# Gate and up products of a two-level block scheme: sums accumulated in PSUM chains, the operand sums moved between GpSimd and DVE

### What does this kernel compute?

```python
xf = x.astype(jnp.float32) / 128.0
gate = jnp.einsum('bsh,ih->bsi', xf, w_gate)      # (2048 x 1024) by (1024 x 2752)
up = jnp.einsum('bsh,ih->bsi', xf, w_up)
inter = jax.nn.silu(gate) * up
inter_q = jnp.trunc(jnp.clip(inter * 128.0, -128.0, 127.0)).astype(jnp.int8)
down = jnp.einsum('bsi,hi->bsh', inter_q.astype(jnp.float32), w_down)
out = jnp.trunc(jnp.clip(down * 128.0, -128.0, 127.0)).astype(jnp.int8)
```

### Which lines change?

The seven products of a pair are taken in another order and accumulate in PSUM: b11, t2, t3 and t4 in one chain, t1 and b22 in a second place, b21 in a third. Between links of the chain ACT copies the partial result out (after b11, after t1, after t2); DVE has three sums a pair where it had five. GpSimd makes four weight sums a pair with four operations (five before), and the token sums go to DVE. The mask of the truncation is written in BF16 to a buffer of its own. At the start of a chunk the products b11 and b21 of the first pair stand before the wait for the previous chunk's half, and the loads and casts follow that order. The diff, cut to its core (GpSimd's make_sums had the same lines with gpsimd in place of vector):

```diff
-W_OPS = ("b11", "t3", "t2", "t1", "b21", "t4", "b22")
-X_OPS = ("a11", "s3", "s2", "s1", "a12", "a22", "s4")
-X_ORDER = ("a11", "a12", "s3", "a22", "s2", "s1", "s4")
+W_OPS = ("b11", "t1", "t2", "b22", "t3", "b21", "t4")
+X_OPS = ("a11", "s1", "s2", "s4", "s3", "a12", "a22")
+FIRST_OPS = ("b11", "b21", "t1", "t2", "b22", "t3", "t4")
+X_ORDER = ("a11", "a12", "s3", "a22", "s1", "s2", "s4")
 MADE_X = ("s2", "s3", "s4", "s1")
 OPS = len(W_OPS)
-T_STEPS = 5
-T_MADE = {"t3": 1, "t2": 3, "t1": 4, "t4": 5}
+T_ORDER = ("t1", "t2", "t3", "t4")
 W_SEQ = 1 + PAIRS * OPS
-SUM_STEPS = 5
+COPIES = 3
+COPY_SEQ = 1 + PAIRS * COPIES
...
-        lower, upper = (bank[2], bank[3]) if par == 0 else (bank[0], bank[1])
-        p1, p6, p7, p5 = lower[:, 0:HT], lower[:, HT:FCH], upper[:, 0:HT], upper[:, HT:FCH]
-        return {"b11": p1, "b21": p1, "t2": p6, "t3": p7, "t4": p7, "t1": p5, "b22": p5}
+        up, over = (bank[2], bank[1][:, HT:FCH]) if par == 0 else (bank[0], bank[1][:, 0:HT])
+        chain, second = up[:, 0:HT], up[:, HT:FCH]
+        return {"b11": chain, "t2": chain, "t3": chain, "t4": chain, "t1": second, "b22": second, "b21": over}
...
-        def make_t(chunk, p):
+        def make_t(chunk, p, name):
             n, par, h = p
-            made = (n + chunk * PAIRS) * T_STEPS
-            begin = isinstance(n, int) and n == 0
-            b11, b12, b21, b22 = (raw_block(par, name) for name in ("b11", "b12", "b21", "b22"))
-            pool.wait_ge(pair_in[par], pair_in_count(chunk, par, h))
-            if begin and chunk == 0:
-                pool.wait_ge(proj_done[1], per_u)
-            elif begin:
-                pool.wait_ge(piece_done[0], chunk * KT)
+            b11, b12, b21, b22 = (raw_block(par, block) for block in ("b11", "b12", "b21", "b22"))
+            if name == "t1":
+                pool.wait_ge(pair_in[par], pair_in_count(chunk, par, h))
+            if isinstance(n, int) and n == 0:
+                if name == "t3":
+                    pool.wait_ge(rest_multiplied, 3 * (chunk + 1))
+                elif chunk == 0:
+                    pool.wait_ge(proj_done[1], per_u)
+                else:
+                    pool.wait_ge(piece_done[1], chunk * KT)
+            elif name == "t2":
+                pool.wait_ge(t_made, t_count(chunk, n - 1, "t4"))
+                pool.wait_ge(w_ready, split_count(chunk, n - 1, "t2"))
             else:
-                pool.wait_ge(multiplied, product_count(chunk, n - 1, "t3"))
-            nc.gpsimd.tensor_tensor(t_raw["t3"], b12, b22, ALU.subtract).then_inc(t_made, 1)
-            if begin and chunk > 0:
-                pool.wait_ge(y_stored[0], 16 * HK * chunk)
-            elif not begin:
-                pool.wait_ge(w_ready, split_count(chunk, n - 1, "t2"))
-            if not begin:
-                pool.wait_ge(t_made, made + 1)
-            nc.gpsimd.tensor_tensor(t_raw["t2"], b22, b12, ALU.subtract).then_inc(t_made, 1)
-            pool.wait_ge(t_made, made + 2)
-            nc.gpsimd.tensor_tensor(t_raw["t2"], t_raw["t2"], b11, ALU.add).then_inc(t_made, 1)
-            if not begin:
-                pool.wait_ge(multiplied, product_count(chunk, n - 1, "t1"))
-            nc.gpsimd.tensor_tensor(t_raw["t1"], b12, b11, ALU.subtract).then_inc(t_made, 1)
-            if begin and chunk > 0:
-                pool.wait_ge(piece_done[1], chunk * KT)
-            elif not begin:
-                pool.wait_ge(multiplied, product_count(chunk, n - 1, "t4"))
-            pool.wait_ge(t_made, made + 3)
-            nc.gpsimd.tensor_tensor(t_raw["t4"], b21, t_raw["t2"], ALU.subtract).then_inc(t_made, 1)
+                pool.wait_ge(multiplied, product_count(chunk, n - 1, name))
+            if name == "t2":
+                pool.wait_ge(t_made, t_count(chunk, n, "t1"))
+            elif name == "t4":
+                pool.wait_ge(t_made, t_count(chunk, n, "t2"))
+            one, other = {"t1": (b12, b11), "t2": (b22, t_raw["t1"]), "t3": (b12, b22), "t4": (b21, t_raw["t2"])}[name]
+            nc.gpsimd.tensor_tensor(t_raw[name], one, other, ALU.subtract).then_inc(t_made, 1)
+        def make_all(chunk, p):
+            for name in T_ORDER:
+                make_t(chunk, p, name)
...
-        def copy_p1(chunk, p):
+        def copy_first(chunk, p):
             n, par, h = p
             act.wait_ge(multiplied, product_count(chunk, n, "b11"))
             act.wait_ge(summed, sum_count(chunk, n, 0))
-            nc.scalar.copy(first_sum, product_ps(par)["b11"]).then_inc(p1_copied, 1)
...
+        def copy_second(chunk, p):
+            n, par, h = p
+            act.wait_ge(multiplied, product_count(chunk, n, "t1"))
+            if isinstance(n, int) and n == 0:
+                act.wait_ge(silu_ready, place(chunk, 0) * 2)
+            else:
+                act.wait_ge(product, place(chunk, n))
+            nc.scalar.copy(both_up[:, 1, :], product_ps(par)["t1"]).then_inc(copied, 1)
+        def copy_sum(chunk, p):
+            n, par, h = p
+            act.wait_ge(multiplied, product_count(chunk, n, "t2"))
+            nc.scalar.copy(both_up[:, 0, :], product_ps(par)["t2"]).then_inc(copied, 1)
...
         def silu_first(chunk, p):
             n, par, h = p
-            act.wait_ge(multiplied, product_count(chunk, n, "b21"))
-            nc.scalar.activation(val[:, 0:HT], product_ps(par)["b21"], ACT.Silu, scale=1.0 / 128.0
-                                 ).then_inc(silu_ready, 1)
+            act.wait_ge(summed, sum_count(chunk, n, 3))
+            nc.scalar.activation(val[:, 0:HT], val[:, 0:HT], ACT.Silu, scale=1.0 / 128.0).then_inc(silu_ready, 1)
         def silu_second(chunk, p):
             n, par, h = p
-            act.wait_ge(summed, sum_count(chunk, n, 4))
-            nc.scalar.activation(val[:, HT:FCH], val[:, HT:FCH], ACT.Silu, scale=1.0 / 128.0).then_inc(silu_ready, 1)
+            act.wait_ge(multiplied, product_count(chunk, n, "t4"))
+            nc.scalar.activation(val[:, HT:FCH], product_ps(par)["t4"], ACT.Silu, scale=1.0 / 128.0
+                                 ).then_inc(silu_ready, 1)
...
-        def section(chunk, p, before, rows, after):
-            cast_w(chunk, p, "b22")
-            take_signs(before, rows)
-            copy_p1(chunk, p)
-            for name in ("b11", "t3", "t2", "t1"):
+        def section(chunk, p, rows, after):
+            copy_first(chunk, p)
+            take_signs(place(chunk, p[0]), rows)
+            copy_second(chunk, p)
+            cast_w(chunk, after, "b11")
+            copy_sum(chunk, p)
+            for name in ("t1", "t2", "b22", "t3", "b21"):
                 cast_w(chunk, after, name)
             silu_first(chunk, p)
-            cast_w(chunk, after, "b21")
             silu_second(chunk, p)
             cast_w(chunk, after, "t4")
...
+        def make_sums(chunk, k):
+            a11, a21, a12, a22 = (x_sums[k % 2][:, kk, t, :] for kk, t in ((0, 0), (0, 1), (1, 0), (1, 1)))
+            made = (chunk * HK + k) * len(MADE_X)
+            dve.wait_ge(sums_in[k % 2], 32 * (chunk * 2 + k // 2 + 1))
+            nc.vector.tensor_tensor(a22, a21, a22, ALU.add).then_inc(sum_made, 1)
+            nc.vector.tensor_tensor(a21, a21, a11, ALU.subtract).then_inc(sum_made, 1)
+            dve.wait_ge(sum_made, made + 2)
+            nc.vector.tensor_tensor(a11, a22, a11, ALU.subtract).then_inc(sum_made, 1)
+            dve.wait_ge(sum_made, made + 3)
+            nc.vector.tensor_tensor(a12, a12, a11, ALU.subtract).then_inc(sum_made, 1)
         def split_w(chunk, p, name):
             n, par, h = p
             dve.wait_ge(w_cast, split_count(chunk, n, name))
+            if name == "t1":
+                dve.wait_ge(t_made, t_count(chunk, n, "t2"))
             low(w_lo[name], w_source(par, name), w_hi[name]).then_inc(w_ready, 1)
...
-        def sum_firsts(chunk, p):
-            n, par, h = p
-            ps = product_ps(par)
-            dve.wait_ge(multiplied, product_count(chunk, n, "t2"))
-            dve.wait_ge(p1_copied, n + (chunk * ICH + 2))
-            nc.vector.tensor_tensor(first_sum, ps["t2"], first_sum, ALU.add).then_inc(summed, 1)
-            dve.wait_ge(summed, sum_count(chunk, n, 1))
-            dve.wait_ge(multiplied, product_count(chunk, n, "t3"))
-            nc.vector.tensor_tensor(both_up[:, 1, :], ps["t3"], first_sum, ALU.add).then_inc(summed, 1)
-        def sum_second_up(chunk, p):
-            n, par, h = p
-            dve.wait_ge(summed, sum_count(chunk, n, 2))
-            dve.wait_ge(multiplied, product_count(chunk, n, "t1"))
-            nc.vector.tensor_tensor(both_up[:, 1, :], product_ps(par)["t1"], both_up[:, 1, :], ALU.add
-                                    ).then_inc(summed, 1)
-        def sum_second_gate(chunk, p):
-            n, par, h = p
-            dve.wait_ge(multiplied, product_count(chunk, n, "t4"))
-            nc.vector.tensor_tensor(val[:, HT:FCH], product_ps(par)["t4"], first_sum, ALU.add).then_inc(summed, 1)
         def sum_first_up(chunk, p):
```

(225 more changed lines are left out.)

139 lines of the change are left out of this document (56 added, 83 removed).

### What does the profiler show before the change?

How to read it: one execution, slowest core, us unless ns; L and a number is a source line. 1 busy time by engine, 2 the same in 40 slices (tenths; PEclk the granted TensorE clock), 3 DMA queues, 4 the chain that set the end, 5 groups by cost and what they waited for, 6 DMA issues and landing times.

```text
span 2133.8 us, 29218 instructions
## 1 busy us (share of the span) xinstructions
PE 1981.1 (93%) x10376; PEld 1601.8 (75%) x10376; DVE 1486.9 (70%) x1775; ACT 915.1 (43%) x1190; POOL 565.8 (27%) x334
## 2 busy tenths in 40 slices
PE   8999999999968999799999999999799999999997
PEld 7878887888856777577777777887577777777885
DVE  3225676676577854788888888557788888887446
ACT  3335566665556622533333334224433333334222
POOL 0001111211122335144443434400334343433000
PEclk9999999999979999899999999999899999999998
DMA  6469568587295479311111113744211111112322
GB/s 198 143 194 238 172 175 222 172 206 211 80 267 165 160 220 342 146 41 59 39 59 39 59 39 92 250 138 172 108 40 59 39 59 46 52 39 79 136 68 93
DMA packets 217938, 273.14 MB, mean 128 GB/s; under 512 B 107920, under 2 KB 169488, under 8 KB 213392
## 3 DMA queue, kind: packets, MB, share of 16 engines
q1 hardware_dynamic: 217872, 272.25, 41.4%
HBM read 205.11 MB, written 67.11 MB: 128 GB/s over the span
## 4 chain that ended last, share of the span: by engine, by line
PE 50%; DVE 29%; issue 6%; SPq 5%; DMA 5%; ACT 4%; DVEq 1%; POOL 0%; ACTq 0%; POOLq 0%
PE tile_ps L793 22%; PE bank L2010 13%; PE bank L1970 12%; DVE near L1750 4%; DVE b_lo L1635 3%; DVE t_lo L1635 3%; DVE val L1724 2%; DVE mag L1748 2%; ACT mag L1470 2%; DVE val L1726 1%; DMA x<-o_scratch 1%; DVE near L1745 1%; DVE both_up L1697 1%; DVE both_up L1714 1%; DVE first_sum L1694 1%
## 5 line engine op out<-in xcount | busy, mean ns | idle before, releaser
L793 PE MATMUL tile_ps<-x_hi,w_hi 128*128 128x512 f32 x768 | 302.6, 394 | 9.5 <-DVE x_lo L663 9.3
L793 PE MATMUL tile_ps<-x_lo,w_hi 128*128 128x512 f32 x768 | 299.8, 390 | 0.0
L793 PE MATMUL tile_ps<-x_hi,w_lo 128*128 128x512 f32 x768 | 299.6, 390 | 0.0
L668 DVE TENSOR_TENSOR w_lo<-w_raw,w_hi 128x1024 fp32r<-128x1024 f32 x96 | 126.2, 1315 | 232.4 <-ACT w_hi L531 231.5
L2010 PE MATMUL bank<-inner,down_hi 128*128 128x512 f32 x704 | 226.7, 394 | 0.0
L2010 PE MATMUL bank<-inner,down_lo 128*128 128x512 f32 x672 | 215.4, 392 | 0.0
L1970 PE MATMUL bank<-s_hi,t_hi 128*128 128x512 f32 x504 | 201.5, 400 | 11.6 <-DVE t_lo L1635 11.5
L1970 PE MATMUL bank<-s_hi,t_lo 128*128 128x512 f32 x504 | 199.6, 396 | 0.0
L1970 PE MATMUL bank<-s_lo,t_hi 128*128 128x512 f32 x504 | 198.3, 394 | 0.0
L793 PEld LDWEIGHTS tile_ps<-x_hi,w_hi 128*128 128x128 f32 x768 | 144.6, 188 | 44.4 <-DVE w_lo L668 7.6
L1635 DVE TENSOR_TENSOR t_lo<-t_raw,t_hi 128x512 fp32r<-128x512 f32 x126 | 129.1, 1025 | 56.8 <-ACT t_hi L1428 56.8
(11 more groups left out here) (169 smaller groups left out, 4298.5 us busy)
## 6 DMA issues: line engine op xcount, KB each, us to landing
w_raw<-in_w_qkv SPq DMA_DIRECT2D x96, 512.0 KB, 4.0
pair_raw<-in_w_gu SPq DMA_DIRECT2D x84, 512.0 KB, 4.2
qkv_scratch<-stage SPq DMA_DIRECT2D x96, 256.0 KB, 3.2
down_raw<-in_w_d SPq DMA_DIRECT2D x32, 704.0 KB, 4.1
q_in<-qkv_scratch SPq DMA_DIRECT2D x32, 256.0 KB, 6.8
k_in<-qkv_scratch SPq DMA_DIRECT2D x32, 256.0 KB, 9.6
v_in<-qkv_scratch SPq DMA_DIRECT2D x32, 256.0 KB, 12.5
o_scratch<-o_out SPq DMA_DIRECT2D x16, 512.0 KB, 8.0
```

The source lines that it names most:

```text
L668: nc.vector.tensor_tensor(w_lo[s][:], w_raw[s][:], w_hi[s][:].bitcast(F32), ALU.subtract).then_inc(w_ready[s], 1)
L793: last = nc.tensor.matmul(tile_ps[s][:], w[s][:, k, :], x[:, k, :], start=(k == 0 and n == 0), stop=(k == KT - 1 and n == 2))
```

### How long did it take before?

| | before |
|---|---|
| measured, median of 3 | 2135.12 us |
| the profiled execution: its own time, its span | 2135.58 us, 2133.8 us |
| PE (TensorE matmul) busy | 1981.1 us, 93% |
| DVE (VectorE) busy | 1486.9 us, 70% |
| ACT (ScalarE) busy | 915.1 us, 43% |
| POOL (GpSimd) busy | 565.8 us, 27% |
| mean granted TensorE clock | 0.978 |

### What did the forecast say?

TensorE was taken to bound the kernel; 60 to 64 us from the pairs and 4 to 8 us from chunk starts were summed as 2135 less 67, 2068 us. The prediction was 2069 us, between 2050 and 2095.

### Did it help?

Faster: a run takes 3.1% less time than it did.

The kernel after takes 2068.74 us (median of 4 runs, 2066.5 to 2070.61) beside 2134.8 us before: ratio 0.9693, 95% interval 0.9676 to 0.971, 66 us less.

What follows compares the result with a forecast made beforehand.

Steps and rivals of the forecast that it cites:

- One wait a pair, 40 pairs at 1.5 to 1.6 us, 60 to 64 us: In the pairs, TensorE's wait before t4 for DVE's sum of t3 goes: 60 to 64 us over some 40 pairs.
- The period of 19.25 us: Time TensorE wants for a pair's seven products, 2.75 us each; the old pairs came 20.93 us apart.
- PSUM chains, fewer sums and a cheaper mask: In the pairs, partial sums stay in PSUM, DVE loses two 0.68 us sums, and its 2.20 us mask subtraction becomes BF16.
- DVE's work falls from 17.8 to about 16 us a pair: In the pairs, DVE's estimated work drops to about 16 us and so fits under TensorE's 19.25 us.
- Two products of the first pair in front of the wait at a chunk's start, 4 to 8 us gained: At chunk starts, two products now precede TensorE's wait (8.1 and 7.4 us in the second chunk): 4 to 8 us for both.
- The token sums on DVE cost nothing: 32 token-sum operations of about 0.7 us each lie where DVE is half idle, so they add no time.
- The large term: The loss in front of t4 removed from some 40 pairs at 1.5 to 1.6 us, 60 to 64 us.
- the small ones: Chunk starts, 4 to 8 us gained from two products placed before the wait; token sums on DVE, no cost.

### Why the time was predicted right, and its parts were not

The main cause: before the change DVE's queue came too late, once in each pair, to the sum that takes up the product t3, which TensorE must wait for before it writes the product t4 to the same place in PSUM. TensorE stood still for 1.3 us each time. In the new order of products and of DVE's queue that sum ends 1.9 us before t4 wants to start, and TensorE runs through the pairs: 436 matmuls in 100 us, 403 before. Two runs show that the place in the queue is both enough and needed. The old kernel with only its two sums moved ahead of two low parts took 2072.61 us (2134 before, 2068.74 after the whole change). The new kernel with only that sum moved behind two operations, one of which waits for the product right before t4, took 2132.04 us.

Why the old queue came too late has a second half that no run separates. The two low parts ahead of the sums took 1.78 us each (1013.90 to 1015.68 and 1015.60 to 1017.38 us). Both ran into a weight sum of GpSimd and ended 0.55 us after it; elsewhere in the pairs the same operation takes 0.68 us. By an estimate from these rows, without that overlap the sum in front of t4 would have ended 2.2 us earlier, and the wait of 1.28 us would have gone with the order left as it was. GpSimd's sums were not moved in any run.

Point by point:

- **One wait a pair, 40 pairs at 1.5 to 1.6 us, 60 to 64 us: right.** Moving the sums in the old kernel took 64.7 us out of the two gate and up stages (each from the first matmul of a chunk's rest to its first down matmul) and 61 us off the kernel's time; the whole change took 74.5 us out of the stages. The period of 19.25 us that was read from the spacing of matmuls is what came (84 matmuls in 19.3 us).
- **That PSUM chains, fewer sums and a cheaper mask bring it: the wrong attribution.** The prediction argued that DVE's work falls from 17.8 to about 16 us a pair and so fits under TensorE's 19.25 us; but 17.8 us is under it too, so by its own numbers load could not explain the wait. The work fell to 15.2 us (78.66 of 100 us in pairs of 19.27 us), but 16.7 us fit as well (173.4 of 200 us, the old kernel with its sums moved ahead, where the low part of t3 no longer meets GpSimd and takes 0.68 us), and 14.1 us did not help when the sum was late (134.33 of 200 us in pairs of 20.97 us, the run at 2132 us). Load was the limit in none of these runs. A queue that is worked off in order was: the Trainium skill has it in "PSUM — Partial Sum Buffer", section Engine vs sequencer instructions, where the queues of ScalarE, VectorE and GpSimd are called strict FIFO. The runs agree: half a microsecond off the mask's subtraction gave 22 us in the old kernel, where it stood in front of a late sum, and putting it back in the new kernel gave 3.5 us, within the intervals.
- **Two products of the first pair in front of the wait at a chunk's start, 4 to 8 us gained: the wrong sign.** With them put back behind the rest the new kernel took 2060.87 us, 8 us less. In the first chunk the first of them waits 3.75 us, after which matmuls of 628 ns stand where 394 ns is the rule; the granted clock is 0.91 and 0.92 over 840 to 900 us, and 1.00 with the products late. What failed is the premise that these products were ready: b11's low part starts at 864.64 us on DVE, behind the last tile's norm, and behind b11 in TensorE's order stand products of the rest that start at 860.3 us when b11 and b21 are late. The waits in the first stage are 12.1 and 8.9 us; the rest of the 7.3 us is slower matmuls, as far as the traces tell. The second chunk shows 0.5 us.
- **The token sums on DVE cost nothing, because it is half idle there: wrong, by 5 to 9 us.** Most need 0.69 us each, but they wait for a DMA three times, 32.0 us in all (14.7, 8.7 and 8.7 us), and the next tile's norm stands behind them in the queue. TensorE waited 10.9 us for those norms, 6.1 us before the change. TensorE reached the first product of the rest at 856.0 us, 848.7 before, and at 849.8 us with the sums back on GpSimd, where the kernel took 2059.68 us (9.1 us less; by the traces 5.4 us). Counting busy time instead of what a waiting instruction holds up was the failed step.
- **What was not counted.** In the last pair of a chunk the wait for the sum was 2.57 us, and a wait of 0.71 us for a low part of the down weights took its place; at the second chunk's start the waits fell a little (8.1 and 7.4 us before; 8.8, 2.2, 1.7 and 1.0 us after), and the slowest 30 us there had a granted clock of 0.72 with 37 matmuls before (1500 to 1530 us) and of 0.88 with 76 after (1470 to 1500 us). With the loss from the early products already taken off, the two stages gained 9.8 us (74.5 less 64.7) beyond what the order alone gave, a difference of single profiled executions, and so good to a few us only. How the start's share divides among the new order of loads, casts and low parts was not tried.

That the forecast of 2069 us met 2068.74 us to within a microsecond is luck. The large term was sized rightly, and the errors in the small ones nearly cancel: 7.3 us lost ahead of the stages where 0 was written, and 9.8 us gained within them beside the wait, where 4 to 8 us were written for a reason that the run with the products late refutes.

### What carries over to other kernels?

When the busiest engine waits once per turn for one instruction of another engine, look first at what stands ahead of that instruction in its in-order queue, and move it; here two sums moved in the source gave 61 of 66 us, and a whole new scheme of accumulation was not needed for it. Work that waits for a DMA does not belong in front of work that the busiest engine waits for, however idle the queue's engine looks. And work put early into an idle stretch, if it is itself not ready, holds up work behind it that is: here it cost 8 us.

### What did the runs show of the hardware?

DVE's low parts of 128 x 512 took 0.68 us or 1.6 to 1.8 us in the pairs, and the trace says when. GpSimd's timeline in the old kernel with the sums first:

```profile
1022.61 2.16 POOL L1335 TENSOR_TENSOR t_sum<-t_sum,pair_raw 128x512 f32<-128x512 f32 x1
1024.73 1.29 POOL L1338 TENSOR_TENSOR t_raw<-pair_raw 128x512 f32<-128x512 f32 x1
```

The low part of b11 started at 1024.94 us inside GpSimd's 1.29 us, took 1.63 us and ended at 1026.57 us, 0.55 us after GpSimd's; that of t3, with GpSimd silent, took 0.68 us. The sum at 1023.53 us, which reads PSUM, took 0.68 us inside GpSimd's 2.16 us. The Trainium skill, "SBUF — State Buffer", section SBUF: two separate sides, says that a DVE instruction with two SBUF inputs and a GpSimd instruction that reads SBUF share a pair of ports, which one of them holds for a whole instruction. These rows agree, and so do the two low parts of 1.78 us in the old kernel, which end 0.56 and 0.55 us after GpSimd's operations; no run isolated it.
